# Layer 0 maxima ahead of the last quarter's layer 1 split, and the first chunk's row factors spread by TensorE

## What was changed

Three things. In the feature stage of an AB phase, VectorE takes layer 0's maxima and shifted logits directly behind the third quarter of the split, and `high(2)` and the first half of the fourth quarter come after them. TensorE spreads the first four columns of `R` for layer 0 over all partitions itself, with four transposes of a broadcast column into `accB`, and ScalarE copies the 512 columns into `Rb[:, H, :]`, ahead of the first scaled features. The DMA that read chunk 0's layer 0 row factors back from DRAM is gone; those of chunks 1 to 3 stay, and so does the store to DRAM.

```diff
                 if kind != "B":
                     store_rows(kind, ph, 0)
-                    load_rb(ph, 0, H)
...
                 exps(0)
+                act.wait_ge(S["rb_spread"], ph + 1)
+                nc.scalar.activation(Rb[:, H, :], accB[:, 0, :], ACT.Copy).then_inc(S["rb_made"], 1)
                 scale_features(0)
                 move_rows(kind, ph, 0)
...
+                def spread_rows():
+
+                    pe.wait_ge(S["exp_ready"], 2 * layer_index(ph, 0) + 2)
+                    if kind == "AB":
+                        pe.wait_ge(S["b_moved"], H * NC * (ph - 1) + 1)
+                    for k in range(CH):
+                        last = nc.tensor.transpose(accB[:, 0, k * P:(k + 1) * P],
+                                                   R[:, H, k:k + 1].to_broadcast([P, P]), ident[:, :])
+                    last.then_inc(S["rb_spread"], 1)
...
                 turn_max(0)
                 mean(0)
+                spread_rows()
                 turn_rows(0)
...
                     for t in range(1, NC - 1):
                         split_features(t)
                         high(t - 1)
-                    split_features(NC - 1, [0])
-                    high(NC - 2)
                     if not both:
-                        split_features(NC - 1, [1])
+                        split_features(NC - 1)
+                        high(NC - 2)
                         high(NC - 1)
                 if kind != "B":
                     maxima(0)
                     shifted(0)
+                    if both:
+                        high(NC - 2)
+                        split_features(NC - 1, [0])
                     mean(0)
...
                     if e[0] == "A":
                         j = e[1]
+                        if j == 0 and c == 0:
+                            dve.wait_ge(S["rb_made"], ph + 1)
+                        elif j == 0:
+                            dve.wait_ge(rb_in[H], 16 * ((NC - 1) * ph + c))
                         if j == 0:
-                            dve.wait_ge(rb_in[H], 16 * n + 16)
```

More of the change, by code:

```diff
@@ L213, in gat_two_layers @@
             a_moved a_den a_rec a_sum x1_ready mean_added b_moved b_sum b_den x2_ready
-            out_done rows_out rb_in0 rb_in1 rb_in2 rb_in3 rb_in4 passed""".split()
+            out_done rows_out rb_in0 rb_in1 rb_in2 rb_in3 rb_in4 rb_spread rb_made passed""".split()
         S = {n: sem(n) for n in names}
```

## The program it belongs to

```python
h = jnp.maximum(_layernorm(x), 0.0)
x = x + _L0_gnn_ref(h, adj, L0_gnn_W, L0_gnn_a_src, L0_gnn_a_dst)
h = jnp.maximum(_layernorm(x), 0.0)
x = x + _L1_gnn_ref(h, adj, L1_gnn_W, L1_gnn_b, L1_gnn_a)

# layer 0
h = jnp.einsum('bnf,of->bno', x, W)
e = leaky_relu((h @ a_src)[:, :, None] + (h @ a_dst)[:, None, :], 0.2)
alpha = softmax(jnp.where(adj == 0, -1e9, e), axis=-1)
h_prime = jnp.einsum('bij,bjo->bio', alpha, h)
# layer 1: the same for four heads of 64 features, with the bias b on its features
```

## The kernel as it stood

| what | value |
|---|---|
| time, median of 3 runs | 2777.57 us (2777.02 to 2782.05) |
| time of the profiled execution | 2781.38 us, span 2779.2 us |
| TensorE matmul busy | 2467.9 us (89%) |
| VectorE busy | 2011.5 us (72%) |
| ScalarE busy | 1626.1 us (59%) |
| GpSimd busy | 1385.4 us (50%) |
| mean granted TensorE clock | 0.953 |
| VectorE's idle time ahead of the layer 0 tiles (L1033), ended by the DMA into `Rb` | 45.6 us in 11 waits |
| VectorE's idle time ahead of the same tiles, ended by TensorE (L827) | 341.8 us in 108 waits |

### Profiler output for the unedited kernel

One profiled execution on the slowest core, in us unless ns is written; L12 is line 12 of the kernel. 1 busy time (PEld: TensorE's weight loads), 2 busy tenths in 40 slices (PEclk: granted clock), 3 DMA queues, 4 the chain that ended last, 5 costly groups with the idle time before them and its releaser, 6 DMA issues. The chain is left out here.

```text
span 2779.2 us, 56693 instructions
## 1 busy us (share of the span) xinstructions
PE 2467.9 (89%) x22166; PEld 2233.7 (80%) x22166; DVE 2011.5 (72%) x3326; ACT 1626.1 (59%) x3058; POOL 1385.4 (50%) x1757
## 2 busy tenths in 40 slices
PE   4996999979998799979999699996999979995786
PEld 3774999869997699968998599985999769994786
DVE  1557777587776777776777777768777677776996
ACT  4015666566665656657566566656666566562664
POOL 2113455545554455553555445563555535554576
PEclk9998999989999899998999899998999989997898
DMA  7641244313432144322443224431444213200010
GB/s 131 76 61 28 36 79 74 47 32 66 72 56 51 27 68 71 51 51 35 66 68 48 54 32 74 81 53 28 61 74 61 43 36 58 50 17 24 24 39 16
DMA packets 197737, 147.26 MB, mean 53 GB/s; under 512 B 143072, under 2 KB 144224, under 8 KB 197472
## 3 DMA queue, kind: packets, MB, share of 16 engines
q1 hardware_dynamic: 179040, 110.07, 16.8%
q0 software_dynamic: 18432, 33.56, 14.7%
HBM read 193.60 MB, written 50.66 MB: 88 GB/s over the span
## 5 line engine op out<-in xcount | busy, mean ns | idle before, releaser
L655 ACT ACTIVATE shared<-Rb,w 128x512 int8<-128x512 f32 x1728 | 1079.1, 718 | 309.2 <-DVE shared L1105 309.2
L827 PE MATMUL accA<-S,shared 128*128 128x257 f32 x4096 | 970.5, 390 | 61.0 <-DVE shared L1033 57.4
L846 PE MATMUL accB<-Sw,shared 128*128 128x195 bf16 x7680 | 966.1, 248 | 10.8 <-DVE shared L1109 8.8
L827 PEld LDWEIGHTS accA<-S,shared 128*128 128x128 f32 x4096 | 769.2, 193 | 165.9 <-DVE shared L1033 65.6
L852 PE MATMUL accB<-Sv,shared 128*128 128x130 f16 x7680 | 755.6, 221 | 0.0
L1033 DVE SCALAR_TENSOR_TENSOR shared<-Rb,w,mask 128x512 f32<-128x512 f32 x512 | 422.2, 839 | 387.5 <-PE accA L827 341.8
L846 PEld LDWEIGHTS accB<-Sw,shared 128*128 128x128 fp8e4 x7680 | 635.9, 98 | 53.4 <-issue 12.9
L852 PEld LDWEIGHTS accB<-Sv,shared 128*128 128x128 fp8e4 x7680 | 570.4, 98 | 0.0
L474 POOL TENSOR_SCALAR shared<-shared 128x260 f32<-128x260 f32 x128 | 144.2, 1127 | 635.5 <-ACT shared L697 630.7
L1105 DVE TENSOR_TENSOR shared<-shared,mask 128x512 uint32<-128x512 uint32 x432 | 335.0, 776 | 138.0 <-ACT shared L655 98.5
L1109 DVE TENSOR_TENSOR shared<-shared,mask 128x512 uint32<-128x512 uint32 x512 | 395.7, 773 | 10.4
(11 more groups left out here) (103 smaller groups left out, 2381.1 us busy)
## 6 DMA issues: line engine op xcount, KB each, us to landing
Rb<-R_dram SPq DMA_DIRECT2D x160, 256.0 KB, 3.4
adj_bytes<-in_adj POOLq DMA_DIRECT2D x128, 256.0 KB, 5.3
xb<-in_x SPq DMA_DIRECT2D x32, 512.0 KB, 3.9
out<-xb SPq DMA_DIRECT2D x32, 512.0 KB, 2.8
mask<-adj_bytes SPq DMA_TRANSPOSE x128, 4.4
shared<-in_W SPq DMA_DIRECT2D x2, 256.0 KB, 3.0
R_dram<-R_rows SPq DMA_DIRECT2D x8, 32.0 KB, 1.8
a_cols<-in_a SPq DMA_DIRECT2D x8, 0.2 KB, 11.0
```

Source lines behind the costliest of these rows:

```text
L655: last = nc.scalar.activation(cmp[:, slot, jj // 2, of_pair(jj % 2, 0, CI)], Rb[:, h, :], ACT.Sign, bias=w[1][:, JG * g + jj, h:h + 1], sc ...
L827: last = nc.tensor.matmul(accA[:, k, 0:F + 1], tiles[:, j % RING, k * P:(k + 1) * P], S0[:, j, 0:F + 1], start=j == 0, stop=j == NJ - 1)
L846: nc.tensor.matmul(acc[:, bank, col:col + NS], bits[:, g % BRING, 1, jj // 2, of_pair(jj % 2, k * P, P)], Sw[:, j, h, :, :].rearrange("p a ...
```

## On the chip

The edit saved 1.1% of the run time.

| kernel | median | range | runs |
|---|---|---|---|
| before, beside the change | 2778.45 us | 2777.02 to 2782.05 | 4 |
| with the change | 2749.08 us | 2748.07 to 2750.63 | 4 |

The ratio is 0.9891, with a 95% interval of 0.9876 to 0.9906: the change takes 29.4 us off.

What follows compares the result with a forecast made beforehand. TensorE was taken to bound the steps. Seven boundaries gave 24.5 us and phase 0 about 4.5, sum 29 us, less 1 us for stretched VectorE operations: 28 us gained, predicted 2749.5 us, between 2740 and 2761.

Steps and rivals of the forecast that it cites:

- A microsecond earlier at the boundary is a microsecond of the total: At each boundary: every microsecond by which a phase's first layer 0 tile comes earlier comes off the total, once per boundary.
- The early maxima by themselves give little; what goes is the wait for the spread rows: At a boundary: maxima move up about 7 us, but VectorE's queue limits next, so only its 3.5 us wait goes.
- Seven boundaries of 3.5 us: VectorE's wait for the spread rows goes at each of seven boundaries: 7 x 3.5 = 24.5 us.
- Phase 0 gives about 4.5 us: In the first phase, without split work, about 4.5 us of the 6.36 us wait were expected to go.
- One microsecond off for operations that stretch beside GpSimd's: Deduction of 1 us from the summed gain, for VectorE operations that stretch beside GpSimd's in the new order.
- The low clock stays as it is: At a phase's start: the first 16 matmuls run at the low clock, 5.99 us, expected unchanged.
- The way to the other side: TensorE's clock rises later, costing 35 us against 28 gained: 2785 us; chance of slower by over 0.2%: 0.04.

## Review

### Why the prediction was right, and where only the sum was

**The main cause.** The kernel became 29.4 us faster because TensorE, which is the limit of the steps, gets its first layer 0 tile of each phase earlier. Before, VectorE finished its last split work and then idled until the first chunk's row factors had come back from DRAM: 3.4 to 3.7 us at six boundaries, 7.2 at one, 6.36 in phase 0. With the change that wait is gone at all seven mixed boundaries, and in phase 0 2.94 us of another wait are left. The two parts were also run alone: with only the spread by TensorE the kernel took 2762.77 us, with only the new order 2759.56, against 2777.74 before, so both are causes. Counted from the end of VectorE's split of the third quarter (called the common point here), the third layer 0 tile of a phase reaches TensorE after 24.69 us in place of 28.25. Over all boundaries and phase 0 that adds up to 31.6 us, where the profiled spans differ by 30.7.

**"A microsecond earlier at the boundary is a microsecond of the total."** It held when read at the third tile, within about 1 us over the whole kernel. It doesn't hold at the first tile, which came 4.34 us earlier in phases 2 to 7: 0.79 us of that are lost before the third. At the boundary shown, TensorE was busy without a gap for 70 us before, and for 68.28 of 70 now.

**"The early maxima by themselves give little; what goes is the wait for the spread rows."** The first half is wrong. With the new order alone, and the trip through DRAM kept, the kernel took 2759.56 us against 2777.74, 18.2 us off; with the spread alone it took 2762.77, 15.0 us off. Either hides most of the same 3.5 us (1.1 to 1.6 us of a wait are left at a boundary), the order by letting the last split run during the trip, the spread by replacing the trip. The step that failed was to give all of the wait to the spread, because VectorE's queue is the next limit; the queue's work is also what can hide the trip. That the queue is the next limit under the whole change was right: with one of VectorE's subtractions cut so that the queue got 1.00 us shorter, the first tile came 1.00 us earlier at all seven boundaries.

**"Seven boundaries of 3.5 us."** The right wait, mis-sized twice. First, VectorE's chain itself became shorter in the new order: its last split ends 12.63 us after the common point in place of 13.43, and 0.66 of these 0.80 us are idle time that went: VectorE's move of the feature means out of PSUM no longer waits 0.50 us for TensorE, and its read of the maximum waits 0.35 us in place of 0.50. With the 3.5 us this is 4.3 us at the first tile. Second, at phase 1's boundary the store landed after 3.2 us and the read back after 4.9, and VectorE waited 7.2 us; one boundary was read and six were taken to be like it. The sum of 24.5 us measured 6 x 4.34 + 8.08 = 34.1 at the first tile, and 28.2 at the third.

**"Phase 0 gives about 4.5 us."** It gave 3.4. VectorE waits for ScalarE to move the rows out of PSUM. ScalarE now waits for the four transposes and makes the copy into `Rb` (0.60 us) first, which pushed that move from 3.59 to 4.86 us after the maxima started.

**"One microsecond off for operations that stretch beside GpSimd's."** Too little. In the new order the first two tiles of a phase take 3.32 us in place of 1.42, beside a subtraction of GpSimd's. The give-back is 0.79 us at each of six boundaries and 1.2 us at phase 1's, 5.9 us in all. The tiles account for the 0.79: before, the third tile started 4.37 us after the 16 matmuls of the first two had ended; by that it would come at 13.39 + 6.12 + 4.37 = 23.88 us with the change (an estimate), and it comes at 24.69, 12.10 us after VectorE's first tile whichever time the matmuls took. With GpSimd's subtraction cut to one column the tiles took 1.41 us again and the 4.37 us held again. The kernel then took 2746.60 us against 2749.08, with ranges that overlap; the third tile came only 0.34 us earlier, since the 16 matmuls took 6.58 us in that execution.

**"The low clock stays as it is."** The granted clock was 0.50, which is 1.2 GHz of 2.4, at the first tile of every phase in both kernels. When it rose was not the same at each boundary, but the 16 matmuls took 6.15 us in the mean of phases 2 to 7 before, and 6.12 with the change. The way to the other side, in which the tiles run some 5 us longer per boundary at the low level, did not occur.

So the number was right with the boundaries' term too small (24.5 us for 34.1), phase 0's too large (4.5 for 3.4) and the give-back too small (1 for 5.9). Their sum is 31.6 us in the profiled executions, where 28 were forecast and the medians show 29.4; that the number is within 0.4 us is luck, since the errors cancel. The mechanism, a wait that ends and a queue that becomes the next limit, was right for the whole change and wrong for its parts.

### What to carry to other kernels

When an engine idles for a round trip, there are two cures: shorten the trip, or move work of the waiting engine behind the trip's start. Try each alone, since both draw on one wait: where it was 7.2 us long, the first tile's matmul came 5.0 and 5.9 us earlier with one of them, and 8.1 with both. In the other phases it came 1.3 and 2.1 us earlier with one, and 4.3 with both, because with one alone the tile fell beside another engine's work. Two such gains can neither be added nor taken to be the same. And read every instance of the wait rather than one, and the stretch after it too: what comes earlier also comes beside other work, and a microsecond won at the first tile was worth about 0.8 at the third.

### What the runs showed of the hardware

A small VectorE operation can cost as much as a GpSimd operation that started ahead of it. With the change, a subtraction of 16 elements per partition took 1.55 us, where it takes 0.18 us in phase 0:

```profile
1224.17 2.17 POOL L442 TENSOR_TENSOR shared<-shared,Sv 128x1040 f32<-128x1040 f32 x1 [3.90 <-DVE Sv L989]
...
1224.82 1.55 DVE L937 TENSOR_TENSOR dd<-S,d_max 128x16 f32<-128x16 f32 x1
```

It ends at 1226.37, GpSimd's at 1226.34. The other 16-element subtraction, that of the run with the last quarter's subtraction on one column, took 1.80 us and ended at 1226.37 too, beside a GpSimd operation that ended at 1226.32. The Trainium skill, in "SBUF — State Buffer", section "Who interferes with whom", states that a VectorE instruction with two SBUF inputs contends with a GpSimd instruction that reads SBUF, and that the port pair they share is an exclusive lock, so that the order of issue decides which of the two is blocked. The trace agrees: in these two cases VectorE's instruction started second and ended within 0.05 us of GpSimd's end. What follows for an experiment: cutting the size of such an operation takes away little, as long as the other engine's stays.

The trip of 8 KB through DRAM and back as 256 KB took 4.76 us before the change at the boundary shown (from the row move at 1254.40 to the first tile at 1259.16), and about 8.4 at phase 1's (from the row move at 257.99 to the first tile; a store of 3.2 us and a read of 4.9, each from issue to landing). The DMA engines were busy 17% of the first of these stretches and 42% of the second. Four transposes of a broadcast column and one ScalarE copy took from 1227.81 to 1229.63, 1.8 us. TensorE had nothing else to do then; ScalarE's scaled features stood behind the copy.

With the change, the 16 matmuls of a phase's first two tiles took between 5.13 and 6.72 us in phases 2 to 7, though they started 13.34 to 13.65 us after the common point each time. What decides when the clock rises from 0.50 was not tried. In that kernel it made no difference: the third tile came at 24.64 or 24.65 us in five of these six phases, whichever clock the first two had.
